# A transformer layer's prologue on one core: order of work, and which queue issues which load

**Profile.** One profiled execution on the slowest core, in us unless ns is written; L12 is line 12 of the kernel. 1 busy time (PEld: TensorE's weight loads), 2 busy tenths in 40 slices (PEclk: granted clock), 3 DMA queues, 4 the chain that ended last, 5 costly groups with the idle time before them and its releaser, 6 DMA issues.

```text
span 550.3 us, 12233 instructions
## 1 busy us (share of the span) xinstructions
PE 449.1 (82%) x3569; PEld 343.8 (62%) x3570; DVE 326.2 (59%) x1037; ACT 287.0 (52%) x443; POOL 275.5 (50%) x383
## 2 busy tenths in 40 slices
PE   3678999999998842999999992678635999899970
PEld 1343444444443442999999992247524999899970
DVE  5778878888884668344444442827594444344434
ACT  3452666666667622666666651163314666566630
POOL 4733555465555316477777752000054677677740
PEclk9876999999999965799999996589655999999995
DMA  4495435343331102111111124000011111111117
GB/s 120 131 188 176 108 95 140 106 125 108 102 102 53 65 1 86 32 49 46 50 47 49 49 44 135 34 1 0 1 82 27 40 44 49 44 49 47 47 35 233
DMA packets 28996, 40.46 MB, mean 74 GB/s; under 512 B 6904, under 2 KB 19768, under 8 KB 28712
## 3 DMA queue, kind: packets, MB, share of 16 engines
q1 hardware_dynamic: 21392, 26.76, 16.9%
q0 software_dynamic: 5248, 10.75, 7.4%
q10 hardware_dynamic: 2328, 2.62, 1.3%
HBM read 27.14 MB, written 11.53 MB: 70 GB/s over the span
## 4 chain that ended last, share of the span: by engine, by line
PE 63%; DVE 17%; DMA 6%; issue 5%; POOL 4%; ACT 3%; ACTq 1%; SPq 0%; POOLq 0%; DVEq 0%
PE PS L434 11%; PE PS L426 11%; PE PS L442 11%; PE PS L1195 7%; PE PS L1231 7%; PE PS L1220 6%; DVE XW L206 3%; DVE hs L1369 2%; DMA G<-xn_dram,gidx 2%; DMA SCR<-y_dram 2%; PE PS L417 2%; DVE half_stat L195 1%; POOL y_dram L585 1%; PE PS L1200 1%; DVE X L621 1%
## 5 line engine op out<-in xcount | busy, mean ns | idle before, releaser
L1102 ACT ACTIVATE SCR<-PS 128x1024 f32<-128x1024 f32 (+1 forms) x96 | 81.0, 880 | 56.2 <-PE PS L1220 54.5
L534 DVE TENSOR_TENSOR hs<-hs,PS 128x512 f32<-128x512 f32 x78 | 53.6, 688 | 91.5 <-PE PS L434 91.5
L585 POOL DMA_INDIRECT y_dram<-ytile,sidx x78 | 79.9, 1024 | 55.0 <-PE PS L417 30.2
L496 ACT ACTIVATE wcur<-WE 128x1024 f32 x78 | 82.6, 1059 | 42.3 <-PE PS L434 32.4
L578 POOL DMA_INDIRECT G<-xn_dram,gidx x78 | 80.3, 1029 | 28.5 <-issue 23.2
L1369 DVE CUSTOM_DVE_ANT_0 hs<-PS,later 128x384 bf16<-128x384 f32 (+1 forms) x128 | 76.3, 622 | 20.7 <-PE PS L1195 20.4
L426 PE MATMUL PS<-xt,wcur 128*128 128x128 f32 x624 | 84.7, 280 | 0.0
L434 PE MATMUL PS<-xt,wcur 128*128 128x128 f32 x624 | 84.2, 279 | 0.0
L442 PE MATMUL PS<-WE,hs 128*128 x624 | 82.6, 275 | 1.3 <-DVE ytile L550 1.3
L426 PEld LDWEIGHTS PS<-xt,wcur 128*128 128x128 f32 x624 | 78.4, 197 | 0.0
L434 PEld LDWEIGHTS PS<-xt,wcur 128*128 128x128 f32 x624 | 77.8, 196 | 0.1
(11 more groups left out here) (175 smaller groups left out, 567.2 us busy)
## 6 DMA issues: line engine op xcount, KB each, us to landing
QA<-q_dram SPq DMA_DIRECT2D x16, 288.0 KB
KA<-k_dram SPq DMA_DIRECT2D x48, 96.0 KB
xn_dram<-XW SPq DMA_DIRECT2D x2, 1088.0 KB, 4.2
WE<-wg SPq DMA_DIRECT2D x8, 256.0 KB, 2.8
WE<-wu SPq DMA_DIRECT2D x8, 256.0 KB, 2.9
WE<-wd SPq DMA_DIRECT2D x8, 256.0 KB, 2.8
SCR<-y_dram SPq DMA_DIRECT2D x8, 256.0 KB, 5.4
SCR<-y_dram ACTq DMA_DIRECT2D x8, 256.0 KB, 5.9
```

Source lines behind the costliest of these rows:

```text
L496: nc.scalar.activation(wcur[par][:, :], WGU[:, ds(off, 2 * HID)], ACT.Copy).then_inc(s["w"], 1)
L534: nc.vector.tensor_tensor(hs[par][:, :], hs[par][:, :], PS[:, 3 + par, :], ALU.mult).then_inc(s["h"], 1)
L585: nc.gpsimd.indirect_dma_start(y_dram[f], bass.IndirectOffsetOnAxis(sidx[:, n:n + 1], axis=0), ytile[n % 2][:, :], None, bounds_check=(2 * ...
L1102: nc.scalar.activation(PT[par][:, a0:a0 + na, SEG[kb]:SEG[kb] + n], src, ACT.Exp).then_inc(exp_done, 1)
```

**Starting point.**

| | value |
|---|---|
| median of three runs | 553.2 us |
| the profiled execution's own time, and its span | 552.01 us, 550.3 us |
| busy over the span: PE, DVE, ACT, POOL | 82%, 59%, 52%, 50% |
| 0 to 10 us: PE, DVE, ACT busy; granted clock; DMA share | 1.32, 5.98, 2.67 us; 1.00; 0.57 |
| 10 to 20 us | 7.20, 6.56, 4.41 us; 1.00; 0.32 |
| 20 to 30 us | 7.27, 6.50, 5.16 us; 0.75; 0.49 |
| 30 to 40 us | 8.12, 8.08, 6.44 us; 0.84; 0.97 |
| 40 to 50 us | 7.95, 7.81, 0.00 us; 0.50; 0.63 |
| 50 to 60 us | 9.38, 9.07, 6.45 us; 0.89; 0.36 |

**Task.**

```python
x = L0_attn_a_x                                   # 4 batches x 512 x 128, float32
x = x + attn_a(layernorm(x), W_kqv, m)            # the stage in which the change acts
x = x + ffn(layernorm(x), Wr, Wg, Wu, Wd)         # 8 experts, top 2
x = x + attn_b(layernorm(x), Wq, Wk, Wv, Wo)      # linear attention
x = x + ffn(layernorm(x), Wr, Wg, Wu, Wd)

def attn_a(x, W_kqv, m):                          # 16 heads of 8
    k, q, v = split(x @ W_kqv, 3)
    score = einsum('bqhd,bkhd->bhqk', q, k) / sqrt(128) + m * (key - query)
    score = where(causal, score, -inf)
    return einsum('bhqk,bkhd->bqhd', softmax(score), v)
```

**Change tried.** In the order of the program: the slopes are issued by Pool in place of ACT; ACT takes the first square root ahead of the scaling of the weights; on ACT and DVE the work of batches 0 to 3 is interleaved in another order; the causal rows are issued by Pool, behind its third part of batch 1, in place of SyncE; the maxima of unit 0 are loaded from ACT's queue; and SyncE stores batches 2 and 3 once those maxima are ready, with no load of its own ahead of them.

```diff
--- before.py
+++ after.py
@@ -810,6 +810,12 @@
             ln_scale(dve, link, 3, 3)
 
 
+        def load_max(queue, u, hg):
+            queue.wait_ge(cparts_ready, u + 1)
+            for i in range(NPART):
+                queue.dma_start(QA[hg][MAX0 + i:MAX0 + i + 1, :].rearrange("o (k t) -> o k t", t=P),
+                             cparts[hg % 2][:, i, :]).then_inc(crows_loaded[hg % 2], 16)
+
         @block.sync
         def _(sp):
             def load_x(g):
@@ -836,12 +842,6 @@
                 for j in range(NPART):
                     r0 = PROD0 + NPART * HD * j
                     sp.dma_start(KA[hg][r0:r0 + NPART * HD, :], k_rows[b1, :, cols]).then_inc(qk_loaded[hg], 16)
-
-            def load_max(u, hg):
-                sp.wait_ge(cparts_ready, u + 1)
-                for i in range(NPART):
-                    sp.dma_start(QA[hg][MAX0 + i:MAX0 + i + 1, :].rearrange("o (k t) -> o k t", t=P),
-                                 cparts[hg % 2][:, i, :]).then_inc(crows_loaded[hg % 2], 16)
 
             def store_parts(g):
                 sp.wait_ge(part3_pool, 2 * g)
@@ -861,16 +861,11 @@
             sp.wait_ge(parts_stored[0], 96)
             for hg in range(HG):
                 load_operands(0, hg)
-            sp.wait_ge(cuts_ready, 2)
-            for hg in range(HG):
-                for side, A in enumerate((QA, KA)):
-                    sp.dma_start(A[hg][KROWS:MAX0, :].rearrange("r (a t) -> r a t", t=S),
-                                 CUTS[:, side, :].unsqueeze(1).to_broadcast([NCUT, GH, S])).then_inc(cuts_loaded[hg], 16)
             store_parts(1)
-            load_max(0, 0)
+            sp.wait_ge(cparts_ready, 1)
             store_parts(2)
             store_parts(3)
-            load_max(1, 1)
+            load_max(sp, 1, 1)
             for g in range(1, B):
                 sp.wait_ge(parts_stored[g], 64)
             for hg in range(HG):
@@ -895,11 +890,11 @@
                     u = b * HG + j + 1
                     sp.wait_ge(st_ready, NX * u)
                     load_operands(b + 1, j)
-                    load_max(u + 1, (j + 2) % HG)
+                    load_max(sp, u + 1, (j + 2) % HG)
                     load_expert_part(b, j)
             for j in range(HG):
                 if j < 2:
-                    load_max(U - 2 + j, HG - 2 + j)
+                    load_max(sp, U - 2 + j, HG - 2 + j)
                 load_expert_part(B - 1, j)
             ffn_sync(sp, 0)
             ffn_sync(sp, 1)
@@ -919,6 +914,10 @@
                 ins.then_inc(pool_chain, 1)
                 pool.wait_ge(pool_chain, count[0])
 
+            for hg in range(HG):
+                r0 = GH * PROD0 * hg
+                pool.dma_start(slope[r0:r0 + GH * PROD0, :],
+                               slopes[GH * hg:GH * hg + GH, :].unsqueeze(0).to_broadcast([PROD0, GH, 1])).then_inc(ld_pos, 16)
             nc.gpsimd.memset(zeros16[:, :], 0.0)
             link(nc.gpsimd.iota(place[:, :], pattern=[[1, S]], base=-(S // 2), channel_multiplier=0))
             for hg in range(2, HG):
@@ -967,6 +966,11 @@
             nc.gpsimd.affine_select(out=CUTS[:, 1, :], in_=CUTS[:, 1, :], pattern=[[1, S]], compare_op=ALU.is_ge,
                                     fill=0.0, base=-CUT, channel_multiplier=-CUT).then_inc(cuts_ready, 1)
             third_part(1)
+            pool.wait_ge(cuts_ready, 2)
+            for hg in range(HG):
+                for side, A in enumerate((QA, KA)):
+                    pool.dma_start(A[hg][KROWS:MAX0, :].rearrange("r (a t) -> r a t", t=S),
+                                   CUTS[:, side, :].unsqueeze(1).to_broadcast([NCUT, GH, S])).then_inc(cuts_loaded[hg], 16)
             for i in range(2):
                 link(nc.gpsimd.memset(VU[i][:, :, :, :], 0.0))
                 link(nc.gpsimd.memset(VU[i][:, :, :, HD:HD + 1], 1.0))
@@ -1042,12 +1046,6 @@
                 act.wait_ge(rest1, 2 * g + a + 1)
                 nc.scalar.activation(QKP[g][:, 1, a], QKR[g % 3][:, a], ACT.Copy).then_inc(part2, 1)
 
-            def parts(g):
-                for a in range(2):
-                    first_part(g, a)
-                for a in range(2):
-                    second_part(g, a)
-
             def values(g):
                 act.wait_ge(v_proj, g + 1)
                 nc.scalar.activation(V[:, BT * g:BT * g + BT, :], PS[:, 6 + g % 2, :].rearrange("p (t n) -> p t n", t=BT),
@@ -1057,15 +1055,11 @@
                 nc.scalar.activation(BROWS[:, side, :], place[:, :], ACT.Identity, bias=row_add[:, side:side + 1],
                                      scale=row_mul[:, 1 - side:2 - side]).then_inc(bias_rows, 1)
 
-            for hg in range(HG):
-                r0 = GH * PROD0 * hg
-                act.dma_start(slope[r0:r0 + GH * PROD0, :],
-                              slopes[GH * hg:GH * hg + GH, :].unsqueeze(0).to_broadcast([PROD0, GH, 1])).then_inc(ld_pos, 16)
             act.wait_ge(eps_ready, 1)
             load_table(ACT.Sqrt)
+            ln_scalar_std(act, 0, 0)
             act.wait_ge(ld_wqkv, 16)
             nc.scalar.activation(WQK[:, 0:D], WQK[:, 0:D], ACT.Copy, scale=float(D) ** -0.5).then_inc(wq_scaled, 1)
-            ln_scalar_std(act, 0, 0)
             ln_scalar_copy(act, 0, 0)
             ln_scalar_std(act, 0, 1)
             act.wait_ge(bias_terms, 1)
@@ -1077,17 +1071,27 @@
             for a in range(2):
                 second_part(0, a)
             ln_scalar_std(act, 0, 2)
+            values(0)
+            for a in range(2):
+                first_part(1, a)
             ln_scalar_copy(act, 0, 2)
-            parts(1)
-            values(0)
             ln_scalar_std(act, 0, 3)
+            for a in range(2):
+                second_part(1, a)
+            values(1)
+            for a in range(2):
+                first_part(2, a)
             ln_scalar_copy(act, 0, 3)
-            parts(2)
-            values(1)
-            parts(3)
+            for a in range(2):
+                second_part(2, a)
             values(2)
+            for a in range(2):
+                first_part(3, a)
+            for a in range(2):
+                second_part(3, a)
             values(3)
             load_table(ACT.Exp)
+            load_max(act, 0, 0)
 
             def step(u, par, first=False):
                 act.wait_ge(pv_done, u + 1)
@@ -1347,14 +1351,14 @@
             ln_scale(dve, link, 0, 1)
             dve.wait_ge(ld_const, 16)
             nc.vector.tensor_copy(ident_b[:, :], ident).then_inc(pv_done, 2)
+            stats(2)
             rest(0)
+            nc.vector.tensor_scalar(mask_qk[:, :], upper1, NEG, None, ALU.mult).then_inc(consts_cast, 1)
             third_part(0)
-            for g in range(2, B):
-                stats(g)
-                ln_scale(dve, link, 0, g)
-                if g == 2:
-                    rest(1)
-            nc.vector.tensor_scalar(mask_qk[:, :], upper1, NEG, None, ALU.mult).then_inc(consts_cast, 1)
+            ln_scale(dve, link, 0, 2)
+            stats(3)
+            rest(1)
+            ln_scale(dve, link, 0, 3)
             nc.vector.tensor_copy(upper_b[:, :], upper1).then_inc(normed, 1)
             nc.vector.memset(later[:, 0:S - P], 0.0)
             nc.vector.tensor_scalar(later[:, S - P:S], upper1, NEG, None, ALU.mult).then_inc(consts_cast, 1)
```

**Predicted.** The prediction took a serial prologue up to about 50 us, ending in DVE's maxima reductions, as the bound. Gains of 1.2, 1.6 and about 1.9 us sum to 4.7 us, giving 548.5 us, range 545.8 to 551.8.

**Outcome.** Faster: a run takes 0.67% less time than it did.

The changed kernel took 549.75 us (median of 20 runs, 548.42 to 552.97) against 553.23 us (20 runs, 551.88 to 556.24): ratio 0.9933, 95% interval 0.9921 to 0.9944, which is 3.1 to 4.4 us less.

A forecast was written before the change was run, and what follows sets the result against it.

The forecast's parts named there:

- What bounds the stage: Serial prologue to about 50 us: the program ends earlier by what DVE's maxima reductions of units 0 and 1 start earlier.
- Start, 1.2 us: ACT's first square root, with Pool issuing the slopes, runs at about 4.9 us instead of 6.12: 1.2 us gained.
- Batch 2, 1.6 us: Batch 2's statistics (0.86 + 0.38) move into DVE's idle time before 13.74, the square root's turn too: 1.6 us.
- Batch 3, 1.9 us: Statistics move ahead of batch 1's remainders, ACT's first parts leave the 3.05 us wait for transposes: about 1.9 us.
- Added work: Pool issues 8 broadcasts of 128 KB, perhaps 8 us, sharing transfers with operand loads; unit 0's operands land near 28.
- The rival: Pool's late maxima splitting or full queues hold step 0 back beyond the gain, about 7 us: 555.5 us; slower 0.07.

**Why the prediction was right in direction and range, and off in three of its terms.**

**Direction and size.** Forecast were 548.5 us and a gain of 4.7 us; measured were 549.75 us and 3.5. The main cause is the new order of work on ACT and DVE, in which the layer norm statistics of batches 2 and 3 fill idle time and no longer stand behind other batches' work: with this order alone and every load on its old queue the kernel took 549.94 us against 553.39 (ratio 0.9943, 0.9905 to 0.9980), and with the queue changes alone 552.75 us (0.9990, 0.9972 to 1.0007).

**The sum came near partly by luck.** Forecast were 1.2 us from an earlier start, 1.6 from batch 2 and 1.9 from batch 3, 4.7 in all; the traces show 0.4, 2.5 and 1.6 at the transposes of batch 3, and 4.36 at the reductions. Too much at the start and too little in batch 2 nearly cancelled.

**What bounds the stage.** The forecast said that the end moves by what the first maxima reductions move. They moved by 4.36 us (33.98 to 29.62 us), the first masked scores by 4.37 and the end of the first expert stage by 4.33. This step held in this pair. It need not hold to the microsecond: in the profiled run with Pool's third parts held back until DVE had scaled batch 3, the reductions started 1.6 us before those of the changed kernel, and the routing 0.3 us after it.

**Start, 1.2 us: wrong.** The step that failed: with Pool as issuer of the slopes the first square root runs 1.2 us earlier, and all with it. It ran 1.02 us earlier, but half of that was gone at the transposes of batch 0 (7.90 to 7.43 us), as DVE's scaling took 1.64 us instead of 1.12 beside a memset that Pool now runs behind its issues; and the first parts of batch 0 (the first of the three bf16 pieces of q and k) moved by only 0.04 us (13.14 to 13.10 us). ACT does the bias rows ahead of them, these wait for Pool's short operations on the slopes, and the slopes were there at 7.58 us when ACT issued them and at 7.70 when Pool did. With the slopes put back on ACT the kernel took 549.11 us, no more than the change with its 549.75. About 0.4 us did reach batch 2, by another way: ACT no longer waited 0.22 us for the transposes of batch 1, and the second and third parts of batch 0 came 0.38 us earlier (DVE's third parts at 15.18 instead of 15.56). The forecast had timed the square root and not asked what else the next step waits for.

**Batch 2, 1.6 us: too small.** The forecast was that its statistics and the wait for its square root leave the path. They did, 1.24 and 0.36 us. But its transposes moved from 20.70 to 17.77 us, 2.9 us: beside the 0.4 us from the start, 0.9 us more came as DVE's scaling took 1.11 us instead of 2.01, now that it ran while Pool only issued loads, ahead of Pool's memsets and selects.

**Batch 3, 1.9 us: somewhat too much.** The forecast was that the statistics of batch 3 move ahead of the remainders of batch 1 and that ACT's first parts no longer stand behind a wait. The transposes moved by 4.51 us (27.68 to 23.17), so batch 3 added 1.6. Its scaling began 5.37 us earlier (25.57 to 20.20), 2.4 us more than the transposes of batch 2, but then took 2.91 us instead of 2.05, beside Pool's third parts (20.26 to 22.52 us), a collision that the forecast left out. When Pool was made to begin them after the scaling, this took 1.11 us and the reductions started 1.6 us earlier, at 28.02 us; the kernel took 548.55 us, with an interval that overlaps the changed kernel's. With the slopes back on ACT, the first of the four instructions of this scaling took 2.61 us (from 20.40 us, past the end of a select and of both third parts at 22.92), and the other three 0.33 us each. The Trainium skill, SBUF — State Buffer, section "Who interferes with whom", says that `tensor_scalar` can run in a mode which needs the port pair that VectorE shares with GpSimd, and that whoever issues second is blocked for the other's whole instruction. By that rule, the traces agree that one side stands still: 1.11 us for the four instructions without Pool, 2.91 us beside third parts of 2.26 us. The 2.61 us also show that VectorE can stay blocked over more than one of Pool's instructions.

**Added work.** The forecast was that the causal rows and fuller queues would not hold back step 0 (unit 0's masked scores). This held for the change: its trace has no wait of PE for a load before step 0. Pool's eight issues took 4.4 us (22.47 to 26.84), not the 8 feared, and Pool was not late with the maxima either: it had waited 4.19 us for them when they came at 37.26. The rival, a step 0 held back by the loads, was real in the neighbourhood. With the new order and every load on its old queue, one run waited 1.0 us for the maxima rows, TensorE stayed at 1.2 GHz until past 60 us instead of about 48, and that run took 554.95 us, more than the 553.39 us of before. And where the projections ended earlier, with the slopes back on ACT or with Pool held back, PE waited 1.7 and 1.5 us for unit 0's operands, until 29.77 and 27.38 us; the forecast had them land near 28.

**From 4.4 to 3.5 us.** In the profiled pair the lead fell from 4.33 us at the end of the first expert stage to 1.91 at the end, in two steps: 1.3 us in the linear attention, where the full clock came back near 366 us in both traces, and 1.1 us in the second expert stage. In the eight traces these stretches vary by 1.4 and 1.8 us with the same code, so such a pair can't say what the change itself gives back. By the medians it is 0.9 us, and the interval of the ratio, 3.1 to 4.4 us, reaches to none. What a lasting loss of this kind would come from stays open, and so does the cause of the second step.

**What to carry to other kernels.**

In a serial prologue, look for work that waits on nothing but stands behind a wait (here the statistics of the next batch behind the remainders of the last) and fill the idle time with it; then time each step by the latest of all its inputs, as hastening one that is not last buys nothing. On VectorE's critical path, look at what GpSimd runs at the same moment: a third part that was not yet needed made a scaling 1.8 us longer. And judge a shift of a few microseconds by medians of many runs and by where the trace's milestones lie, since the clock alone moves the end of one run by more than a microsecond.

**What the runs showed of the hardware.**

- Four VectorE `tensor_scalar` of 128x128 float32 took 1.11 us alone or while Pool only issued loads, 1.49 us where Pool ended its subtractions (the third parts) in the first 0.65 us and then issued loads, 2.05 us where memsets followed instead, 2.91, 3.38 and 3.42 us in three kernels beside 2.26 us of Pool's subtractions, and 3.97 us where memsets followed these. Equal neighbours do not give equal times: beside the same memsets and selects it took 2.01 us in one trace and 1.56 in another. The longest case:

```profile
20.31 3.97 DVE L206 TENSOR_SCALAR XW<-X,mean_var,stat 128x128 f32<-128x128 f32 x4
20.61 2.26 POOL L960 TENSOR_TENSOR WE<-WE 128x512 bf16<-128x512 f32 x2
22.82 0.51 POOL L971 MEMSET VU<- 128x512 f32 x1
```

- The moment at which TensorE's full clock (2.4 GHz, after 1.2) comes back does not follow the work alone: it lay near 48 us in the changed kernel and near 52 before, some 2 us after the first masked scores, but past 60 us in one run of the order alone, some 13 us after them, and the way to the routing was 4.4 us longer there than in the changed kernel. The Trainium skill, TensorE: Matmul & The Clock Gate, section "What's actually happening", likewise calls it run-variable how much work runs at the lower clock, and the traces agree; it puts the cost under 1% of a typical span. The 4.4 us are 0.8% of this span, but they are only the excess of one run over another, and still more than the whole change.
- A load of 128 KB of causal rows took Pool 0.56 us to issue and SyncE 0.61 us. The four slope loads took Pool 2.46 us and ACT 3.67 us, and reached Pool's first operation at 7.70 and 7.58 us.
